# First graph layer: accumulators that start from the nodes' own scaled rows, and a dense stage without diagonal products

**Profiler page.** The page is one execution under the profiler, slowest core; times in us unless marked ns, Lnnn a source line. Parts: engine busy times, 40 slices in busy tenths (PEclk is TensorE's granted clock), DMA queues, the critical chain, the costliest instruction groups (busy, mean ns, idle before and its releaser), DMA issues. The chain is left out here.

```text
span 2722.2 us, 43994 instructions
## 1 busy us (share of the span) xinstructions
PE 1671.0 (61%) x9720; PEld 1440.0 (53%) x9721; DVE 1532.1 (56%) x6353; ACT 1260.7 (46%) x4418; POOL 1501.4 (55%) x1585
## 2 busy tenths in 40 slices
PE   7800444556658999846766666666666555655563
PEld 2200344455557888745656555655566445555453
DVE  9999655787456777724334443344434433357773
ACT  8997011234456777612222222222222267776664
POOL 0000677777740000067777777777777577776672
PEclk9955666788789999968777877788877777766766
DMA  2098122334436766423333333333333355579984
GB/s 74 0 359 328 51 67 78 94 109 124 119 105 237 251 246 243 175 83 106 107 102 103 106 107 106 102 104 106 107 106 106 114 172 157 153 231 334 330 297 158
DMA packets 202118, 412.05 MB, mean 151 GB/s; under 512 B 37736, under 2 KB 89308, under 8 KB 202028
## 3 DMA queue, kind: packets, MB, share of 16 engines
q1 hardware_dynamic: 89032, 156.53, 16.7%
q0 software_dynamic: 50176, 102.86, 14.7%
q10 hardware_dynamic: 62820, 151.80, 14.7%
HBM read 257.17 MB, written 153.87 MB: 151 GB/s over the span
## 5 line engine op out<-in xcount | busy, mean ns | idle before, releaser
L554 PE MATMUL acc<-dense,got_a 128*128 x3136 | 564.1, 356 | 442.7 <-POOLq L432 307.5
L554 PEld LDWEIGHTS acc<-dense,got_a 128*128 128x128 f32 x3136 | 526.8, 263 | 481.3 <-issue 480.8
L456 POOL DMA_INDIRECT got_a<-x_dram,src_safe x392 | 370.0, 944 | 497.7 <-DMA x_dram<-dense 378.5
L434 POOL DMA_INDIRECT dense<-y_dram,list_y x392 | 382.9, 977 | 396.2 <-DVE list_y L1007 277.1
L434 POOL DMA_INDIRECT dense<-msg_dram,list_m x392 | 373.2, 952 | 160.1 <-issue 106.9
L456 POOL DMA_INDIRECT got_b<-x_dram,dst_safe x392 | 370.9, 946 | 119.5 <-issue 119.5
L1077 DVE TENSOR_SCALAR got_a<-iota_h,key_rel 128x128 f32<-128x128 f16 x784 | 175.5, 306 | 232.7 <-PE acc L554 232.0
L698 ACT ACTIVATE dense<-acc,dinv 128x128 f32<-128x128 f32 x392 | 111.7, 368 | 381.2 <-PE acc L554 371.1
L1077 DVE TENSOR_SCALAR got_a<-iota_h,dense 128x128 f32<-128x128 f16 x784 | 173.8, 304 | 175.9 <-PE acc L554 174.7
L1203 DVE BATCH_NORM_STATS2 stats<-acc 128x6 f32<-128x128 f32 x196 | 43.6, 285 | 302.1 <-PE acc L622 302.1
L1203 DVE BATCH_NORM_STATS2 stats<-bank 128x6 f32<-128x128 f32 x196 | 43.6, 284 | 295.1 <-PE bank L622 295.1
(11 more groups left out here) (190 smaller groups left out, 3587.0 us busy)
## 6 DMA issues: line engine op xcount, KB each, us to landing
dense<-in_x SPq DMA_DIRECT2D x96, 512.0 KB, 6.7
agg<-dense ACTq DMA_DIRECT2D x98, 256.0 KB, 2.1
msg_dram<-msg ACTq DMA_DIRECT2D x98, 256.0 KB
osum<-dense ACTq DMA_DIRECT2D x98, 256.0 KB
ea<-in_edge_attr SPq DMA_DIRECT2D x97, 256.0 KB
y_dram<-dense ACTq DMA_DIRECT2D x48, 512.0 KB, 8.6
dense<-agg SPq DMA_DIRECT2D x48, 512.0 KB, 5.2
x_dram<-dense ACTq DMA_DIRECT2D x48, 512.0 KB, 4.9
```

Of the source, the lines that this page charges most:

```text
L434: nc.gpsimd.indirect_dma_start(ring[:, i % RING * D:(i % RING + 1) * D], None, table, bass.IndirectOffsetOnAxis(lists[v][:, i:i + 1], 0), ...
L456: nc.gpsimd.indirect_dma_start(got[g][k][:, :], None, x1_dram, bass.IndirectOffsetOnAxis(safe[side][:, t:t + 1], 0), bounds_check=None, oo ...
L554: nc.tensor.matmul(acc_flat[:, bass.ds(to[k], D)], hots[k][:, :], rings[v][:, bass.ds(of[k], D)], start=False, stop=True, skip_group_check ...
```

**Old kernel.**

- median of 3 runs: 2726.35 us (2726.32 to 2728.22)
- profiled execution, its own time: 2724.01 us
- its span: 2722.2 us
- granted TensorE clock, mean: 0.78
- PE / DVE / ACT / POOL busy: 61% / 56% / 46% / 55%

**Computes.**

```python
loop = jnp.arange(n)
src = jnp.concatenate([src, loop]); dst = jnp.concatenate([dst, loop])
deg = segment_sum(ones, dst, n)
dinv = rsqrt(deg)
msg = (x @ W)[src] * (dinv[src] * dinv[dst])[:, None]
h = relu(segment_sum(msg, dst, n) + b)
x1 = layernorm(x + h)
...                      # the second layer: edge messages from x1[src], x1[dst], edge_attr, summed over src
out = layernorm(x1 + h2)
```

**Patch.** The first walk's banks start from rows of `y` instead of zeros: ScalarE's queue loads 512 rows of `y` at a time into four buffers (up to seven groups of nodes ahead of the one being emptied) and ScalarE copies them into the bank in the place where it copied zeros. ScalarE's loop over the 98 banks is written out. The dense stage then has neither the diagonal matrices nor their products, and its turn no longer waits for `x`. Of the eight tiles of a chunk ScalarE normalises five (three before) and VectorE three (five before). TensorE writes the banks once with zeros ahead of the first walk and of the second.

```diff
-ACT_BLOCKS = ((0, 1), (4,))
-DVE_BLOCKS = ((2, 3), (5, 6, 7))
+ACT_BLOCKS = ((0, 1, 2), (3, 4))
+DVE_BLOCKS = (5, 6, 7)
...
+        y_own = [in_t[0][1], in_t[0][2], in_t[1][0], in_t[1][1]]
...
+            def close_banks():
+                for k in range(ACC_BANKS):
+                    last = nc.tensor.matmul(wide[k], zeros[0:3, 0:P], zeros[0:3, :], start=True, stop=True,
+                                            skip_group_check=True)
+                last.then_inc(n_open, 1)
+            pe.wait_ge(s_zero, 1)
+            pe.wait_ge(s_root, 1)
+            close_banks()
...
             def turn_d(q, i):
-                pe.wait_ge(d_own, u + 1)
                 if h == 0:
                     pe.wait_ge(d_sums[k], i * 16 + 16)
-                    pe.wait_ge(d_x[k], i * 16 + 16)
                 since(pe, d_turned, u - 1)
                 for j in range(HALF):
-                    nc.tensor.matmul(bank[h][:, j, :], ain[k][:, h * HALF + j, :], ident[:, :], start=j == 0,
-                                     stop=False, skip_group_check=True)
-                    last = nc.tensor.matmul(bank[h][:, j, :], xin[k][:, h * HALF + j, :], own_part[h][:, j, :],
-                                            start=False, stop=True, skip_group_check=True)
+                    last = nc.tensor.matmul(bank[h][:, j, :], ain[k][:, h * HALF + j, :], ident[:, :], start=j == 0,
+                                            stop=True, skip_group_check=True)
                 last.then_inc(d_turn, 1)
...
+            def load_y_own(n):
+                k, c, half = n % ACC_BANKS, n // 2, n % 2
+                since(act, m_bank, n - ACC_BANKS + 1)
+                act.dma_start(y_own[k][0:held(c), :, :],
+                              node_rows(y_dram, c)[:, half * HALF:(half + 1) * HALF, :]).then_inc(m_own[k], 16)
+            def y_rows(n):
+                k = n % ACC_BANKS
+                act.wait_ge(m_own[k], n // ACC_BANKS * 16 + 16)
+                nc.scalar.copy(bank[k][:, :, :], y_own[k][:, :, :]).then_inc(m_bank, 1)
...
-            def empty(k, i):
-                n = i * ACC_BANKS + k
-                act.wait_ge(m_step, act.value_load(evac_tab[0][0:1, bass.ds(n, 1)], min_val=1, max_val=steps))
-                since(act, m_st[k], i * 16)
+            for n in range(banks_n):
+                k, at = n % ACC_BANKS, n * HALF
+                act.wait_ge(m_step, act.value_load(evac_tab[0][0:1, n:n + 1], min_val=1, max_val=steps))
+                if n == 0:
+                    for first in range(ACC_BANKS, 2 * ACC_BANKS - 1):
+                        load_y_own(first)
+                if n + 2 * ACC_BANKS - 1 < banks_n:
+                    load_y_own(n + 2 * ACC_BANKS - 1)
+                since(act, m_st[k], n // ACC_BANKS * 16)
                 for a in range(HALF):
                     last = nc.scalar.activation(drops[0][k][:, a, :], bank[k][:, a, :], ACT.Copy,
-                                                scale=dinv[:, bass.ds(n * HALF + a, 1)])
+                                                scale=dinv[:, at + a:at + a + 1])
                 last.then_inc(m_out, 1)
                 act.wait_ge(m_out, n + 1)
-                clear_bank(k).then_inc(m_bank, 1)
-                store_bank(agg, i * (ACC_BANKS // 2) + k // 2, k % 2, drops[0][k]).then_inc(m_st[k], 16)
-            over(act, banks_n, ACC_BANKS, (0, empty))
+                if n + ACC_BANKS < banks_n:
+                    y_rows(n + ACC_BANKS)
+                store_bank(agg, n // 2, n % 2, drops[0][k]).then_inc(m_st[k], 16)
-            def own_d(q, i):
-                ...
-            over(act, units, 2 * SLOTS, (3, own_d), (2, turned_d), (-1, normal_act(0)), (-2, normal_act(1)),
+            over(act, units, 2 * SLOTS, (2, turned_d), (-1, normal_act(0)), (-2, normal_act(1)),
                  (0, dev_d), (-3, store_d))
...
             def residual(q, i):
                 dve.wait_ge(d_prod, u + 1)
+                if h == 0:
+                    dve.wait_ge(d_x[k], i * 16 + 16)
...
             over(dve, units, 2 * SLOTS, (0, residual), (-1, rstd_d), (0, stats_d), (-1, shift_d), (-2, normal_d(5)),
-                 (0, moments_d(0)), (-1, normal_d(2)), (-2, normal_d(6)), (0, moments_d(1)), (-1, normal_d(3)),
-                 (-2, normal_d(7)), (0, moments_d(2)))
+                 (0, moments_d(0)), (-2, normal_d(6)), (0, moments_d(1)), (-2, normal_d(7)), (0, moments_d(2)))
```

More of the change, by code:

```diff
@@ L59 @@
 KEY_PAD = 30000
-ACT_BLOCKS = ((0, 1), (4,))
-DVE_BLOCKS = ((2, 3), (5, 6, 7))
-ACT_LAST = 4
+ACT_BLOCKS = ((0, 1, 2), (3, 4))
+DVE_BLOCKS = (5, 6, 7)
 LOG_ROWS = 3
@@ L156, in program @@
         root = sb("root", [P, cols])
-        dinv2 = sb("dinv2", [P, cols])
         dense = sb("dense", [P, 3 * SLOTS * ROWS, D])
@@ L184, in program @@
         tile_is = [rows_of(at, steps) for at in (129, 136, 80, 87)]
-        own_part = [sb(f"own_part{h}", [P, HALF, P]) for h in range(2)]
         turned = [sb(f"turned{h}", [P, HALF, P]) for h in range(2)]
@@ L235, in program @@
             sems("m_got", LANDING), sem("m_ready"), sem("m_hot"), sem("m_step"), sem("m_bank"), sem("m_out"))
-        m_st = sems("m_st", ACC_BANKS)
+        m_st, m_own = sems("m_st", ACC_BANKS), sems("m_own", ACC_BANKS)
         n_got, n_ready, n_hot, n_step, n_bank, n_out, n_sums, n_mean, n_dev, n_open = (
@@ L566, in _ @@
             pe.wait_ge(s_bias, 2)
-            pe.wait_ge(m_bank, ACC_BANKS + banks_n)
+            pe.wait_ge(m_out, banks_n)
             def turn_d(q, i):
                 k, h, u = q // 2, q % 2, i * 2 * SLOTS + q
-                pe.wait_ge(d_own, u + 1)
                 if h == 0:
                     pe.wait_ge(d_sums[k], i * 16 + 16)
-                    pe.wait_ge(d_x[k], i * 16 + 16)
                 since(pe, d_turned, u - 1)
                 for j in range(HALF):
-                    nc.tensor.matmul(bank[h][:, j, :], ain[k][:, h * HALF + j, :], ident[:, :], start=j == 0,
-                                     stop=False, skip_group_check=True)
-                    last = nc.tensor.matmul(bank[h][:, j, :], xin[k][:, h * HALF + j, :], own_part[h][:, j, :],
-                                            start=False, stop=True, skip_group_check=True)
+                    last = nc.tensor.matmul(bank[h][:, j, :], ain[k][:, h * HALF + j, :], ident[:, :], start=j == 0,
+                                            stop=True, skip_group_check=True)
                 last.then_inc(d_turn, 1)
@@ L677, in _ @@
             over(act, chunks, SLOTS_Y, (0, scale_y), (-1, store_y))
[L680 to L684, removed]
-                clear_bank(k).then_inc(m_bank, 1)
-            act.wait_ge(t_table, TABLES)
             def store_bank(table, n_chunk, half, drop):
@@ new lines, in y_rows @@
+            def y_rows(n):
+                k = n % ACC_BANKS
+                act.wait_ge(m_own[k], n // ACC_BANKS * 16 + 16)
+                nc.scalar.copy(bank[k][:, :, :], y_own[k][:, :, :]).then_inc(m_bank, 1)
+            for k in range(SLOTS_Y):
+                act.wait_ge(y_st[k], 16 * len(range(k, chunks, SLOTS_Y)))
+            for n in range(ACC_BANKS):
+                load_y_own(n)
+            act.wait_ge(n_open, 1)
+            for n in range(ACC_BANKS):
+                y_rows(n)
@@ new lines, in _ @@
+            act.wait_ge(t_table, TABLES)
+            for n in range(banks_n):
[7 more added lines that the diff above has]
+                since(act, m_st[k], n // ACC_BANKS * 16)
@@ L795, in load_own @@
                 act.dma_start(x1_slot[c % HALF][0:held(c), :, :], node_rows(x1_dram, c)).then_inc(f_x[c % HALF], 16)
-            act.wait_ge(n_open, 1)
+            act.wait_ge(n_open, 2)
             for n in range(ACC_BANKS):
@@ L896, in _ @@
             dve.wait_ge(s_dinv, 1)
-            nc.vector.tensor_tensor(dinv2[:, :], dinv[:, :], dinv[:, :], ALU.mult)
             words, shifted, flag = sort_x, tmp_i, tmp_f
@@ L1183, in part @@
                         return
-                    if j == DVE_BLOCKS[0][0]:
+                    if j == DVE_BLOCKS[0]:
                         since(dve, d_st[k], i * 16)
```

**Forecast.** The prediction took TensorE, busy without a gap, to bound the dense stage, which is on the path that sets the end. Sum: 2726 - 71 (dense stage) + 3 (first walk's loads) = 2658 us, range 2635 to 2692.

**Effect.** Faster: a run takes 3.2% less time than it did.

The changed kernel takes 2640.23 us (median of 4 runs, 2637.13 to 2642.51) against 2727.11 us for the kernel before beside it: ratio 0.968, 95% interval 0.9664 to 0.9697, 86.9 us less. The profiled execution has a span of 2639.4 us, 82.8 us less than that of before: the one profiled before (2724.01 us) was 3 us under its median, the one after (2641.24 us) 1 us over.

The account below looks back on a forecast made before the run.

Parts of the forecast that it names:

- TensorE bounds the stage, and the stage is on the path to the end: Dense stage: TensorE busy 66.00 of 66.00 us, 6.35 us a chunk; the gathers after it wait for its last store.
- TensorE would need 4.4 us a chunk: Dense stage: 16 records less at about 0.123 us each are worth 1.97 us of TensorE's 6.35 us a chunk.
- I take 4.9 us a chunk: Dense stage: pace assumed after the change, allowing for imperfect overlap and less clock; 49 x 1.45 = 71 us less.
- three limits close together: Dense stage: TensorE 4.4, VectorE about 4.3 and DMA 4.0 us a chunk, within 10%, don't overlap perfectly.
- The fall of the clock: Dense stage: a TensorE with gaps may be granted less than full clock; 0.65 in the slower case.
- VectorE would need 4.3 us and ScalarE less: Dense stage: VectorE falls from 4.9 us a chunk, giving two normalisations to ScalarE, which stays below VectorE and TensorE.
- a chunk's 1.57 MB at 4.0 us: Dense stage: DMA time for a chunk's bytes at the 394 GB/s reached in the load burst.
- The first walk's loads cost 3 us: First walk: 25.7 MB of loads beside its gathers, cost bounded at about 12 us, taken as 3.
- The feared other side: Dense stage at clock 0.65, 6.7 us a chunk (+17 us), walk +12 us: 2755 us; chance of slower 0.04.

**Why the prediction was right in direction and too small.**

**What happened.** The kernel became 86.9 us faster (2727.1 to 2640.2 us), and the gain lies in the dense stage of the first layer, where TensorE works without a gap both before and after. By the two traces that stage is 87.7 us shorter from its first to its last turn (the transposing products that open a unit of 512 nodes), 5.6 us are lost behind it, and the whole span is 82.8 us shorter. Removing the products with the diagonal matrices took 0.89 us of TensorE's time from each of 98 units, 87.2 us by the timeline. With only as many float32 products put back as were removed, and everything else of the change kept, the kernel took 2724.2 us against 2727.0 us before: the products are the gain, and ScalarE's relief, the new split and the dropped wait for `x` bring without their removal at most 5.5 us, by the interval.

The timeline shows it in one unit (start us, us, engine, line, operation). Before:

```profile
952.93 0.49 PE L577 MATMUL acc<-ident,dense 128*128 128x128 f32 x2
...
954.82 1.06 PE L588 MATMUL acc<-w_sb,turned 128*128 128x128 f32 x8
955.81 0.39 PE L590 MATMUL acc<-bias_row,ones_row 3*128 3x512 bf16 x1
956.12 0.49 PE L577 MATMUL acc<-ident,dense 128*128 128x128 f32 x2
```

After:

```profile
953.27 1.16 PE L583 MATMUL acc<-ident,dense 128*128 128x128 f32 x8
954.27 1.06 PE L592 MATMUL acc<-w_sb,turned 128*128 128x128 f32 x8
955.26 0.39 PE L594 MATMUL acc<-bias_row,ones_row 3*128 3x512 bf16 x1
955.57 1.16 PE L583 MATMUL acc<-ident,dense 128*128 128x128 f32 x8
```

From start to start a unit was 1.89 + 0.99 + 0.31 = 3.19 us and is 1.00 + 0.99 + 0.31 = 2.30 us: turn, product, bias. Only the turn changed.

**TensorE bounds the stage, and the stage is on the path to the end: right.** The step said that this engine had no gap while VectorE, ScalarE and the DMA engines had 22% to 30% of their time free. With only the normalisation split anew in the kernel before (two of a chunk's eight tiles moved from VectorE to ScalarE), VectorE lost 9 us and ScalarE gained 14 us of busy time in 120 us, and the kernel stayed at 2727.2 us. In the changed kernel the edge stage's first gather starts at 1081.1 us where it started at 1163.0 us.

**TensorE would need 4.4 us a chunk (1024 nodes, two units): 0.2 us too low.** That step priced a record at 0.123 us, about its share of the whole chunk (6.37 us over 50 records would be 0.127 us). Such an average also holds what stays: the bias product, one record that takes 0.31 us, and the slower first product behind it, 0.33 us from start to start and not 0.22 us. The marginal price of a record is 0.89/8 = 0.111 us, so 16 fewer are worth 1.78 us a chunk, and 6.37 - 1.78 = 4.6 us is what was measured. The page "FP8 and Floating Point Precision" of the Trainium skill, section "TensorE Precision Notes", says that a true float32 product makes four passes through the array; four passes of 128 columns at 2.4 GHz are 0.213 us, an estimate, and the trace agrees roughly: two records, one product, start every 0.222 us.

**"I take 4.9 us a chunk": the term that was mis-sized.** The sum added 0.5 us a chunk because three limits close together would not overlap and because the clock might fall. Neither came: the chunk took 4.60 us at a granted clock of 1.00. The two errors, 0.2 us too little and 0.5 us too much, partly cancel, and that is luck. The 0.3 us that are left are 49 x 0.3 = 15 us of the 18 us between the forecast of 2658 us and the 2640 us measured. TensorE kept the pace although VectorE stood at 95% and the DMA engines at 98%: from 870 to 1020 us the trace shows no wait of TensorE, VectorE or ScalarE for a load. SyncE's queue itself waited 102 of these 150 us until ScalarE was done with a buffer, so the loads were issued as early as the six buffers of each kind allow; whether fewer buffers would do wasn't tried. Even where VectorE set the pace, the chunk was only 2% longer than VectorE's busy time in it: 4.87 us against 4.79 us with two tiles moved back to VectorE, 4.35 us against 4.27 us with the bias product left out. The fall of the clock was feared for a TensorE with gaps. After the change there were none, and with the bias product left out, TensorE busy 89%, the granted clock from 900 to 1020 us was still 1.00.

**VectorE would need 4.3 us and ScalarE less: right, and VectorE is next in line.** VectorE was busy 114.02 us over 26.1 chunks, 4.37 us each, and ScalarE 75% of the time. With the bias product also left out, TensorE got gaps, VectorE stood at 98%, and a chunk took 4.35 us; the kernel took 2632.3 us, only 8 us less. The DMA engines showed 99% there, but the waits led by way of ScalarE to VectorE and none to a load. With the two tiles moved back to VectorE in the changed kernel a chunk took 4.87 us and the kernel 2653.0 us. So moving two of eight tiles to ScalarE, worth nothing before, is worth about 13 us after the products are gone.

**DMA at 98% was not a limit.** With half of the rows of `x` not loaded, the DMA share fell to 87% and the chunk stayed at 4.6 us. The prediction priced a chunk's 1.57 MB at 4.0 us, by a burst of 394 GB/s. The page "DMA: Bandwidth & Descriptors" of the Trainium skill, section "Where 436 GB/s comes from", puts about 358 GB/s as the limit of a core's HBM transfers; by that figure 1.57 MB a chunk are 4.4 us, an estimate. Either is below TensorE's 4.6 us, which is how it came out. The measurements go past the figure: 394 GB/s over 10 us before, 360 GB/s over 120 us with the bias product left out.

**The first walk's loads cost 3 us: too much by 3, within what can be told.** The first walk, which gathers rows along the edges, took 503.2 us without the loads of `y` and 503.3 us with them on one chip, and a gather kept its 0.947 us. In the runs whose gathers took 0.944 us it took 501.1 and 501.8 us in two kernels without the loads and 499.9 to 502.6 us in four with them. ScalarE's copy into a bank took 0.589 us from rows of `y` as from zeros.

**Not foreseen: 5.6 us at the end of the stage.** The last rows of `x` come late, VectorE waits 5.6 us for them, and the stretch from the last turn to the edge stage's first gather grew from 20.2 to 25.8 us. With half of `x` not loaded it was 20.1 us, against 25.6 us with all of it on the same chip, so it comes with the amount of loads under way. The last load of `x` took about 24 us from its issue to VectorE's going on, with the edge stage's loads of `edge_attr` issued right behind it; whether they hold it up was not tried.

The feared other side, a clock of 0.65 in the stage and 12 us more in the walk, did not show in any run: from 900 to 1020 us the granted clock was 1.00 in all of them.

**What to carry to other kernels.**

When one engine runs a stage without a gap, price what is removed by its start-to-start time in the timeline (here 0.89 us a unit) and not by the stage's average per instruction, and take the result at face value as long as the next engine's own sum lies under it (here VectorE's 4.37 us under TensorE's 4.60 us). Work moved between engines that aren't full is worth nothing until the full one is relieved: do the relief first, then the balance (0 us before, 13 us after). High shares of the other engines or of DMA beside an engine without gaps don't say who sets the pace (here DMA at 98% did not, and by the waits it was not the next limit either); a run that makes the suspect lighter tells it.

**What the runs showed of the hardware.**

The 16 DMA engines sustained 343 GB/s at a 98% share, and 360 GB/s at 99% when the core asked faster: the share was nearly full in both, so it is no measure of what they could still move. With a quarter of a chunk's load bytes removed (a sixth of all its bytes), and as many packets as before, the share fell from 98% to 87%, at 285 GB/s.

The same gathers took 944 ns on one chip and 947 ns on another (medians of 392). Over the 784 gathers of the edge stage that is 2 us; the stage itself took 999.1 to 1000.5 us in four kernels on the first and 1002.8 and 1003.9 us in two on the second, though no edit touched it. A comparison in microseconds across two chips would take that for an effect of the edit.

With float32 products of 128x128 by 128x128 one behind another at a granted clock of 1.00, one product is two records in the trace and starts every 0.222 us. TensorE kept a granted clock of 1.00 over 120 us in which it was busy 106.67 us.
